# Vision transformer layer on one core: first stage reordered, transposed tokens stored by groups of eight images

## The diff under test

Pixels are loaded in 9 transfers of 128 partitions in place of 18 of 64, ahead of all else on SyncE's queue; the small biases move to ScalarE's queue, and the projection's weights, the rows, the position table and the attention weights follow the first pixels. A tile's row is now 2 * image + patch row. The second norm's shift is added to the position table before it is spread over the partitions: the sum is stored to device memory and loaded back as the table. VectorE makes two statistics a tile instead of three, ScalarE adds the epsilon and takes both roots in one operation, and the bias after the projection is split over ScalarE (copy from PSUM) and GpSimd (addition), with one more slot of lag. The loop is unrolled. The transposed tokens are kept as (half of the width and group of 8 images, token, image in the group), so that a chunk's 296 columns are contiguous; what writes or reads tiles of them follows.

```diff
 def tile_cols(buf, i, l):
-    v = buf[:, 0:DC * NTOK].rearrange("p (c s b) -> p c s b", c=DC, b=B)
+    v = buf[:, 0:DC * NTOK].rearrange("p (k s e) -> p k s e", s=NPOS, e=IG)
 ...
 def by_tile(ap):
-    return ap.rearrange("p (c h b) -> p c h b", c=DC, b=B)
+    return ap.rearrange("p (k e h) -> p k h e", k=DC * B // IG, e=IG)
 ...
+        def pixels(hp):
+            for c in range(CH):
+                r0 = 2 * PATCH * hp
+                sp.dma_start(xs[:, hp, c, :], a["x"][:, c, r0:r0 + 2 * PATCH, :].rearrange(
+                    "b (h r) q -> b h (r q)", h=2)).then_inc(in_x[hp], 16)
+        pixels(0)
+        sp.dma_start(wp[:, :, :, :], ...).then_inc(in_wp, 16)
+        sp.wait_ge(posb_made, 1)
+        sp.dma_start(a["left"][0, 1:NPOS, :], posb[:, :]).then_inc(pos_stored, 16)
+        for row, name in ((bp_row, "b_proj"), (g2_row, "ln2_g"), (bo_row, "bo")):
+            sp.dma_start(row[:, :], a[name].partition_broadcast(P)).then_inc(in_rows, 16)
+        sp.wait_ge(pos_stored, 16)
+        places(0)
+        for j, name in enumerate(("wq", "wk", "wv", "wo")):
+            sp.dma_start(w_raw[:, j, :, :], ...).then_inc(in_w, 16)
+        pixels(1)
+        places(1)
+        pixels(2)
+        places(2)
 ...
+        STATS, NORM, PROJ, ZBIAS, LN2, TURN, SPLIT = 0, 1, 2, 3, 4, 5, 6
-            return range(2 * l, 2 * l + 2) if l < 4 else ()
+            return {3: range(0, 2), 4: range(2, 5), 5: range(5, 8)}.get(l, ())
 ...
         # ScalarE: bias of the projection, first half
+                    act.activation(zraw[:, r, :], z_bank(r), ACT.Copy).then_inc(zrawd, 1)
         # GpSimd: second half
+                    pool.tensor_tensor(zs[:, r, :], zraw[:, r, :], zbias[:, :], ALU.add).then_inc(zsd, 1)
         # TensorE, slot l: weights first, then transposes of tile l-1, projection of tile l-2
+                for n in weights_of(l):
+                    pe.wait_ge(in_w, 64)
 ...
         # attention, TensorE
-                        rhs = x[:, c * NTOK:(c + 1) * NTOK].rearrange("p (s b) -> p s b", b=B)[:, :, ds(IG * g, IG)]
-                        last = pe.matmul(qkv_bank(i, l), w[:, c, j * P:(j + 1) * P], rhs,
+                        rhs = x[:, ds(g * GC + c * NTOK, GC)]
+                        last = pe.matmul(qkv_row(i, l), w[:, c, j * P:(j + 1) * P], rhs,
 ...
         # attention, ScalarE: the transposed output
-                    dst = attn[:, 0:DC * NTOK].rearrange("p (c s b) -> p c s b", c=DC, b=B)
+                    dst = attn[:, 0:DC * NTOK].rearrange("p (c g s e) -> p c g s e", c=DC, s=NPOS, e=IG)
 ...
         # experts, SyncE: one store of 128 rows a tile
-                    for h2 in range(2):
-                        sp.dma_start(a["left"][:, ds(s, 1), :]..., total[B * h2:B * h2 + B, r, :]).then_inc(stored[r], 16)
+                    sp.dma_start(rows[:, ds(i, 1), :, l, :]..., total[:, r, :]).then_inc(stored[r], 16)
```

More of the change, by code:

```diff
@@ L151, in patch_tokens @@
         g2_row = sb("g2_row", [P, D])
-        b2_row = sb("b2_row", [P, D])
         bo_row = sb("bo_row", [P, D])
[L154 to L158, removed]
+        pos36 = sb("pos36", [NPOS - 1, D])
+        b2_36 = sb("b2_36", [NPOS - 1, D])
+        posb = sb("posb", [NPOS - 1, D])
+        stat = sb("stat", [P, 2, 2 * 6])
+        mv = sb("mv", [P, 2, 2, 2])
@@ L169, in patch_tokens @@
[L169 to L179, removed]
+        in_cls, in_rows, in_b, in_w, in_wp, in_pos36, pos_stored = map(
+            sem, ("in_cls", "in_rows", "in_b", "in_w", "in_wp", "in_pos36", "pos_stored"))
@@ new lines, in patch_tokens @@
+        ident_zero, ident_made, cols_ps, cols_sb, posb_made = map(
+            sem, ("ident_zero", "ident_made", "cols_ps", "cols_sb", "posb_made"))
+        wT_ps, wT_hi, wT_lo, bmat_made, zb_ps, zb_made = map(
+            sem, ("wT_ps", "wT_hi", "wT_lo", "bmat_made", "zb_ps", "zb_made"))
+        gain = [sem(f"gain{k}") for k in range(3)]
+        cls_made, cls_ps, cls_raw, cls_hi, cls_out, cls_lo = map(
+            sem, ("cls_made", "cls_ps", "cls_raw", "cls_hi", "cls_out", "cls_lo"))
+        statd, aggr, sdev, rsd, nmud, xnd, xT_ps, xTd, eps_made = map(
+            sem, ("statd", "aggr", "sdev", "rsd", "nmud", "xnd", "xT_ps", "xTd", "eps_made"))
@@ new lines, in patch_tokens, with tile, roots @@
+        z_ps, zrawd, zsd, stat2d, aggr2, t1d, hnd, h_ps, hrawd, hhi, hlo, hres = map(
+            sem, ("z_ps", "zrawd", "zsd", "stat2d", "aggr2", "t1d", "hnd", "h_ps", "hrawd", "hhi", "hlo", "hres"))
+        STATS, NORM, PROJ, ZBIAS, LN2, TURN, SPLIT = 0, 1, 2, 3, 4, 5, 6
+        SLOTS = NPT + SPLIT
+        def tile(l, lag):
+            n = l - lag
+            return 0 <= n < NPT, n, n % 2
+        def roots(l):
+            return l % 2, slice(0 if l < NPT else 1, 2 if l >= LN2 else 1)
@@ new lines, in places @@
+            def places(hp):
+                s0 = 1 + 2 * GRID * hp
+                sp.dma_start(h[:, hp * GRID * D:(hp + 1) * GRID * D],
+                             a["left"][0, s0:s0 + 2 * GRID, :].rearrange("(h w) d -> h (w d)", h=2).partition_broadcast(B)
+                             ).then_inc(in_pos[hp], 16)
+            pixels(0)
+            sp.dma_start(wp[:, :, :, :],
+                         a["w_proj"].rearrange("(h p c) n -> p h (c n)", h=2, c=CH).rearrange(
+                             "p h (c n) -> p h c n", c=CH)).then_inc(in_wp, 16)
@@ L235, in _ @@
                                base=0, pattern=[[-1, P]], channel_multiplier=1).then_inc(ident_made, 1)
+            pool.wait_ge(in_pos36, 32)
+            pool.tensor_tensor(posb[:, :], pos36[:, :], b2_36[:, :], ALU.add).then_inc(posb_made, 1)
             pool.wait_ge(cols_sb, 2)
             pool.wait_ge(in_wp, 16)
[L239 to L252, removed]
+            for f in (4, 5):
+                out, raw, col = gain_of(f)
+                pool.tensor_scalar(out, raw, col, 1.0, ALU.mult, ALU.mult).then_inc(gain[2], 1)
+            pool.wait_ge(in_rows, 48)
+            for l in range(SLOTS + 1):
+                on, n, r = tile(l, ZBIAS)
+                if on:
+                    if n == 0:
+                        pool.wait_ge(zb_made, 1)
+                    wait(pool, zrawd, n + 1)
+                    wait(pool, t1d, n - 1)
+                    pool.tensor_tensor(zs[:, r, :], zraw[:, r, :], zbias[:, :], ALU.add).then_inc(zsd, 1)
+                if l == 4:
                     pool.wait_ge(cls_made, 1)
@@ L258, in step @@
                     pool.tensor_tensor(tile_cols(hT_lo, HP, 0), by_tile(hraw[:, 0, 0:DC * B]),
-                                       tile_cols(hT_hi, HP, 0).bitcast(F32), ALU.subtract).then_inc(cls_out, 1)
-                if live(i, GRID, l - 4, NPT):
-                    r, n = (l - 4) % 2, i * GRID + (l - 4)
+                                       tile_cols(hT_hi, HP, 0).bitcast(F32), ALU.subtract).then_inc(cls_lo, 1)
+                on, n, r = tile(l, TURN)
+                if on:
                     wait(pool, hnd, n + 1)
-                    alone(pool, carried_pool)
-                    pool.tensor_tensor(h[:, ds(n * D, D)], hn[:, r, :], bo_row[:, :], ALU.add).then_inc(hres, 1)
@@ L265, in step @@
-                if live(i, GRID, l - 5, NPT):
-                    r, n = (l - 5) % 2, i * GRID + (l - 5)
+                    pool.tensor_tensor(h[:, n * D:(n + 1) * D], hn[:, r, :], bo_row[:, :], ALU.add).then_inc(hres, 1)
+                on, n, r = tile(l, SPLIT)
+                if on:
                     wait(pool, hrawd, n + 1)
                     wait(pool, hhi, n + 1)
-                    pool.tensor_tensor(tile_cols(hT_lo, i, l - 5), by_tile(hraw[:, r, :]),
-                                       tile_cols(hT_hi, i, l - 5).bitcast(F32), ALU.subtract).then_inc(hlo, 1)
@@ L279, in _ @@
-            for row, name in ((bp_row, "b_proj"), (g2_row, "ln2_g"), (b2_row, "ln2_b"), (bo_row, "bo")):
-                act.dma_start(row[:, :], a[name].partition_broadcast(P)).then_inc(in_rows, 16)
+            act.dma_start(pos36[:, :], a["pos"][0, 1:NPOS, :]).then_inc(in_pos36, 16)
+            act.dma_start(b2_36[:, :], a["ln2_b"].partition_broadcast(NPOS - 1)).then_inc(in_pos36, 16)
+            act.dma_start(rows4[0:2, :], a["ln1_g"].rearrange("(h f) -> h f", h=2)).then_inc(in_b, 16)
+            act.dma_start(rows4[2:4, :], a["ln1_b"].rearrange("(h f) -> h f", h=2)).then_inc(in_b, 16)
@@ L281, in _ @@
+            act.dma_start(rows12[0:2, :], a["bq"].rearrange("(c p) -> c p", p=P)).then_inc(in_b, 16)
+            act.dma_start(rows12[2:4, :], a["bk"].rearrange("(c p) -> c p", p=P)).then_inc(in_b, 16)
+            act.dma_start(rows12[4:6, :], a["bv"].rearrange("(c p) -> c p", p=P)).then_inc(in_b, 16)
+            act.dma_start(rows12[6:12, :], a["b_qkv"].rearrange("(c p) -> c p", p=P)).then_inc(in_b, 16)
             act.dma_start(hcls[:, 0, :], a["pos"][0, 0, :].partition_broadcast(B)).then_inc(in_cls, 16)
@@ L295, in step @@
+            for l in range(SLOTS + 1):
```

(211 more changed lines are left out.)

158 lines of the change are left out of this document (20 added, 138 removed).

## The program it belongs to

```python
patches = x.reshape(b, C, 6, 16, 6, 16).transpose(0, 2, 4, 3, 5, 1).reshape(b, 36, 768)
z = layernorm(patches, ln1_g, ln1_b) @ W_proj + b_proj
h = concat([cls, layernorm(z, ln2_g, ln2_b)]) + pos_emb              # 64 x 37 x 256
h = layernorm(h + softmax_attention(h; Wq, Wk, Wv, biases) @ Wo.T + bo)
# second block: attention and experts both read h
gate = softmax(h @ W_gate + b_gate); combine = its two largest entries, else 0
h = layernorm(h + softmax_attention(h; W_qkv) + sum_e combine_e * (h @ W_e + b_e))
```

## Baseline

| what | before |
|---|---|
| median of 3 runs | 660.53 us |
| profiled execution, span | 660.7 us |
| TensorE busy | 575.0 us (87%) |
| VectorE, ScalarE, GpSimd busy | 460.0, 299.1, 292.1 us |
| 0 to 10, 10 to 20, 20 to 30, 30 to 40 us: GB/s moved | 201, 230, 252, 230 |
| 0 to 10, 10 to 20, 20 to 30, 30 to 40 us: TensorE busy, us | 1.69, 3.45, 3.94, 9.47 |
| 60 to 80, 80 to 100 us: TensorE busy, us | 18.49, 19.09 |
| 60 to 80, 80 to 100 us: VectorE busy, us | 16.64, 17.57 |
| 160 to 260 us: TensorE busy, granted clock | 100.00 us, 1.00 |
| 260 to 360, 360 to 430 us: granted clock | 0.90, 0.95 |

### Profiler output for the unedited kernel

The page is one execution under the profiler, slowest core; times in us unless marked ns, Lnnn a source line. Parts: engine busy times, 40 slices in busy tenths (PEclk is TensorE's granted clock), DMA queues, the critical chain, the costliest instruction groups (busy, mean ns, idle before and its releaser), DMA issues. The chain is left out here.

```text
span 660.7 us, 15848 instructions
## 1 busy us (share of the span) xinstructions
PE 575.0 (87%) x4501; PEld 439.0 (66%) x4501; DVE 460.0 (70%) x1568; ACT 299.1 (45%) x752; POOL 292.1 (44%) x500
## 2 busy tenths in 40 slices
PE   3397996999999999958999899999489999999950
PEld 2276775777777777636777687776467777777640
DVE  0567885465556655848899789996647777778883
ACT  0345664565545555633433333342234555544541
POOL 2214444663444234214555445544755445665222
PEclk9598998899999999976999989999879999999985
DMA  8991000210000000010000000000061000000005
GB/s 210 246 229 41 1 0 0 65 49 2 1 0 0 0 0 0 20 48 1 10 16 18 19 16 16 17 16 17 12 127 23 2 1 0 0 0 0 1 1 147
DMA packets 14869, 22.73 MB, mean 34 GB/s; under 512 B 1928, under 2 KB 12768, under 8 KB 14816
## 3 DMA queue, kind: packets, MB, share of 16 engines
q1 hardware_dynamic: 13808, 20.68, 13.3%
q10 hardware_dynamic: 1008, 1.44, 0.9%
HBM read 17.27 MB, written 4.85 MB: 33 GB/s over the span
## 5 line engine op out<-in xcount | busy, mean ns | idle before, releaser
L601 POOL TENSOR_SCALAR kbda<-kTa,kmaska 128x296 f32<-128x296 f32 x120 | 59.0, 516 | 69.1 <-ACT kTa L673 67.7
L601 POOL TENSOR_SCALAR kbdb<-kTb,kmaskb 128x296 f32<-128x296 f32 x120 | 59.1, 514 | 21.4 <-ACT kTb L673 20.0
L1015 POOL TENSOR_TENSOR summed<-summed,scaled 128x256 f32<-128x256 f32 (+1 forms) x57 | 42.6, 748 | 45.9 <-ACT scaled L1052 43.0
L732 PE MATMUL ps<-hT_hi,wqkv_hi 128*128 (+1 forms) x192 | 55.1, 372 | 8.6 <-PEq L62 8.1
L1098 PE MATMUL ps<-we_hi,tT_hi 128*128 128x512 f32 (+1 forms) x152 | 54.1, 438 | 0.0
L371 PE MATMUL ps<-wpg,xT 128*128 128x256 f32 x216 | 53.1, 398 | 0.0
L715 PE MATMUL ps<-kbdb,qTb 128*64 128x296 f32 x256 | 46.0, 437 | 7.5 <-DVE kbdb L812 7.4
L620 POOL TENSOR_TENSOR y<-osbb,y 128x256 f32 (+1 forms) x32 | 23.3, 730 | 61.8 <-DVE osbb L806 52.5
L1098 PE MATMUL ps<-we_hi,tT_lo 128*128 128x512 f32 (+1 forms) x152 | 49.1, 405 | 0.0
L1098 PE MATMUL ps<-we_lo,tT_hi 128*128 128x512 f32 (+1 forms) x152 | 49.0, 404 | 0.0
L732 PE MATMUL ps<-hT_hi,wqkv_lo 128*128 (+1 forms) x192 | 48.4, 337 | 0.0
(11 more groups left out here) (189 smaller groups left out, 1490.1 us busy)
## 6 DMA issues: line engine op xcount, KB each, us to landing
xs<-in_x_dram SPq DMA_DIRECT2D x18, 384.0 KB, 15.6
left<-total SPq DMA_DIRECT2D x37, 64.0 KB, 1.9
h<-in_L_tok_pos_emb_dram SPq DMA_DIRECT2D x6, 384.0 KB, 24.5
y<-left SPq DMA_DIRECT2D x2, 1152.0 KB
out_dram<-y SPq DMA_DIRECT2D x8, 288.0 KB
rawa<-in_L_ffn_W_experts_dram SPq DMA_DIRECT2D x8, 256.0 KB, 2.8
wp<-in_L_tok_W_proj_dram ACTq DMA_DIRECT2D x1, 768.0 KB, 4.4
w_raw<-in_L_ffn_W_qkv_dram SPq DMA_DIRECT2D x1, 768.0 KB, 4.1
```

Source lines behind the costliest of these rows:

```text
L601: pool.tensor_scalar(kbd[:, r, c, hh, :], kT[:, r, c * GC:(c + 1) * GC], kmask[:, hh:hh + 1], 1.0, ALU.mult, ALU.mult).then_inc(kbd_made, 1)
L732: last = pe.matmul(qkv_bank(i, l), w[:, c, j * P:(j + 1) * P], rhs, start=(m == 0), stop=(m == len(terms) - 1))
L1015: pool.tensor_tensor(summed[0:m2, r, :], src, scaled[0:m2, q, :], ALU.add).then_inc(sumd, 1)
```

## Measured

The edit saved 4.7% of the run time.

The changed kernel takes 630.25 us (median of 4 runs, 629.06 to 630.76) against 661.06 us for the kernel before in the same comparison: ratio 0.9531, 95% interval 0.9511 to 0.9551. It is 30.8 us faster, 637.5 us were forecast.

A forecast was written before the change was run, and what follows sets the result against it. The prediction held two things worth time: the first stage's start, where what counts is when projections start, and the q, k, v products, with TensorE never idle in attention. 660.5 - 9 - 14 = 637.5 us, range 623 to 654.

The forecast's parts named there:

- The layout: q, k, v products: 296 contiguous columns take 210 ns at full clock, not 247; up to 20 us, counted as 14.
- the engines which write or read tiles of the new layout pay little: New layout's writers: the eight-element runs that ScalarE, VectorE and GpSimd write should cost little; no size given.
- The second projection's start: First stage: TensorE waits for attention weights until about 27 us, so the second projection starts near 29 instead of 38.
- The failing step: First stage, 60 to 100 us: TensorE is 92 to 95% busy, so less VectorE work is worth only about 2 us.
- The slot of lag: First stage: one more slot of lag costs 2 us at the end, within the gain of about 9.

## Afterwards

### Why the prediction was right, and where a term was too small

The time was forecast at 637.5 us, within 623 to 654, and came out at 630.25. Main cause: the change has two gains. TensorE reads the 296 columns of each q, k, v product contiguously, worth about 11.5 us: with that read pattern alone put back, the two attention stretches went from 168.2 and 219.2 us to 174.0 and 224.9. And the first stage ends 16.2 us earlier: 6.9 with its loop written out, 3.9 more with the new loading (and the layout) besides, 5.4 more with the new order and amount of work in the engines' slots, added in this order. The first gain was forecast at 14 us, the second at 9. The attention stretches became 13.8 us shorter together, but some 2 us of that, and 1.4 of the experts' 1.7, came as well when the kernel before had nothing but its first stage's loop written out (174.2, 225.1 and 141.4 us), so the layout did not bring them.

*The layout* was right in mechanism and near in size. The forecast compared a product of 296 columns in runs of 8 (247 ns) with contiguous products of 256 and 512 columns and took the gap for the runs' price. With nothing but that read pattern put back, a product's mean went from 299 to 330 ns again and the kernel from 0.9531 to 0.9703 of the time before, 11.4 us. The six groups of these products in the trace are 151.8 us busy before and 138.3 after, 13.5 us. TensorE had no idle time in attention, so nearly all of it reaches the end. That 14 us came so near is partly luck: the comparison gave up to 20 us, with 210 ns for a contiguous product that took 218, and 6 us were taken off because the mechanism was only inferred.

*That the engines which write or read tiles of the new layout pay little* was right: GpSimd's copies take 423 and 412 ns instead of 405 and 393, ScalarE's copy of the attention's output 304 instead of 296. The experts' stretch did not get longer (142.8 to 141.1 us; 141.4 in the kernel before with its loop written out).

*The second projection's start* was forecast at 29 us and came at 30.50, a hit by luck, for the reason given was not the one. The forecast let 5.4 MB arrive at the 230 GB/s of before, the attention weights last, at 27 us. They were there by 21 us (issued until 15.24, 5.8 us to landing), since 418 GB/s were moved between 20 and 30 us, with transfers of 128 partitions; split into two of 64 they moved 259. TensorE was held up by its own slow start instead: the first projection took 5.12 us where a later one takes 2.76 (most likely at the low clock, see the last section), and the bias product behind it 2.75.

*The failing step* was the next one: that TensorE, 92 to 95% busy between 60 and 100 us, left VectorE's work and everything else in the steady part worth about 2 us, which the extra slot of lag gives back. From the second projection to attention the stage took 78.5 us before and 70.0 after, 8.5 us less, where none was forecast. Most of it is the written-out loop, to which the forecast gave no term: with that alone, the kernel before took 71.8 us here, 6.7 less. What is left, 1.8 us, is no more than the 2 that were given to VectorE. Two things were missed:

- The loop's first turn waited for the pixels of all later pairs of patch rows, not only its own: 7.40 us from the fifth projection to the sixth, with VectorE idle for pixels for 2.85 us until 52.01. It could be read from the code and the trace. With the loop of the kernel before written out and nothing else changed, the gap was 3.71 us and the whole kernel 0.9860 of its time.
- TensorE's busy time was not its floor. The profile models the ends of matmuls, so 18.49 of 20 us looked like a full engine, while a tile needed 3.47 us of it and got a slot of 4.00. The weight loads, 15.53 of 20 us before and 17.93 after, say it better: those of ten tiles took 31.06 us in the 40.04 us of before and 31.07 in the 34.66 of after, while the matmuls' busy time fell from 37.62 to 34.66. The Trainium skill (Perfetto Trace Analysis, Identifying the Most-Contended Engine) states just this: pipelined matmuls make the matmul busy share a poor measure, and the busy share of weight loads a better one. The trace agrees, with 78% before and 90% after.

What held the slot at 4.00 us was partly the loop (3.78 when it was written out; whether its branches or something else of it was not tried), partly VectorE: the changed kernel with the first stage's old order and amount of work on each engine took 3.76, with only the old amount of VectorE work, in the new order, 3.62, the change 3.47. So the new order, with the shared root, brings 0.14 us a tile, and less work 0.15; that the order pays because fewer operations follow the one whose result they need is read from one slot of the trace and not tried by itself. After that TensorE is the limit: from 51 to 87 us the trace has no wait of it, and it is busy 20.00 of 20 us. The steady part's gain does not reach the end whole: between the second projection and the seventh, where the attention weights now stand, the change takes 21.3 us, the kernel before with its loop written out 20.2.

The slot of lag, forecast to cost 2 us at the end, cost little: 10.9 us from the last projection to the first attention product before, 11.2 after.

### What to carry to other kernels

Before calling an engine the floor of a pipelined stage, divide the stage by its tiles and compare the slot with the engine's work for one tile when nothing holds it up; TensorE's busy share hides slack, its weight loads show it. Look at what the first turn of a loop waits for: a wait that covers all later turns puts the last transfer ahead of the second turn's work. And when TensorE is full, compare its time per column between groups of instructions: a group that reads its columns in short runs can be made faster by the layout alone.

### What the runs showed of the hardware

- A moving operand (the columns that stream through TensorE) of 296 float32r columns in 37 runs of 8, at a step of 64, costs about 30 ns more than a contiguous one (330 against 299 ns mean, 246 against 218 ns of busy time).
- Between 20 and 30 us, 259 GB/s were moved with each transfer of pixels and positions split into two of 64 partitions, where 418 were moved with one of 128, at nearly the same DMA busy share (1.06 and 1.02); the kernel before, with 64 partitions for both, moved 227 to 229 GB/s between 24 and 32 us. The Trainium skill (SBUF — State Buffer, "Can I just issue two DMAs to hit both halves?") says that transfers on the two halves of the partitions come one after the other, and that only one that spans all 128 partitions reaches all 16 ports. These numbers agree.
- VectorE's shift-and-gain took 0.97 us in the change where it took 0.48 with the bias on VectorE, while GpSimd ran beside it:

```profile
74.53 0.75 POOL L293 TENSOR_TENSOR hT_lo<-hraw,hT_hi 128x256 fp32r<-128x256 f32 x1
74.60 0.97 DVE L462 SCALAR_TENSOR_TENSOR t<-zs,mv,g_row 128x256 f32<-128x256 f32 x1
```

  It starts 0.07 us behind GpSimd's operation and ends only after it. The Trainium skill (SBUF — State Buffer, Who interferes with whom) says that a VectorE operation with two SBUF inputs contends with a GpSimd one that reads SBUF; these rows agree. No run here tried it apart. TensorE had no wait in this stretch, so it did not show in the time.
- The first projection after the idle start took 5.12 us against 2.76. A stretch there is shown with a granted clock of 1.00, but the clock record of this profile begins only at 26.6 us, so no clock is measured for most of it. The six transposes just ahead of it and those of the next tile are

```profile
20.53 1.54 PE L388 MATMUL ps<-ident,xn 128*128 128x128 f32 x6 [1.81 <-ACT xn L321]
...
29.84 0.82 PE L388 MATMUL ps<-ident,xn 128*128 128x128 f32 x6
```

  and in the kernel before, where a granted clock of 0.50, the level of 1.2 GHz, is on record between 26 and 29 us, the same six took 1.54 us as well:

```profile
27.67 1.54 PE L360 MATMUL ps<-ident,xn 128*128 128x128 f32 x6 [0.62 <-ACT xn L291]
```

  So the low clock, behind an idle start, is the likely reason; it was not tried.
